# Delta rule: keys' evictions, first state and core scaling as activations on ScalarE

**Profiler page.** The page is one execution under the profiler, slowest core; times in us unless marked ns, Lnnn a source line. Parts: engine busy times, 40 slices in busy tenths (PEclk is TensorE's granted clock), DMA queues, the critical chain, the costliest instruction groups (busy, mean ns, idle before and its releaser), DMA issues. The chain is left out here.

```text
span 2987.8 us, 70058 instructions
## 1 busy us (share of the span) xinstructions
PE 2581.8 (86%) x30022; PEld 1819.9 (61%) x30022; DVE 1906.2 (64%) x2965; ACT 977.9 (33%) x2055; POOL 869.5 (29%) x714
## 2 busy tenths in 40 slices
PE   4789975899999999999999999998967967978998
PEld 2545533566766676667666766676735636865664
DVE  2512236888788878887888788876448334346733
ACT  2221123343444344434443444332010610114631
POOL 0232212442444243424342434242001400002420
PEclk9879997999999999999999999999978956999999
DMA  1314001000010000000000100000022002311001
GB/s 40 71 55 124 0 15 39 19 23 5 27 37 23 5 27 27 23 16 27 27 23 5 38 27 23 5 20 9 28 70 38 2 5 80 111 64 52 1 7 42
DMA packets 49811, 95.53 MB, mean 32 GB/s; under 512 B 10403, under 2 KB 30381, under 8 KB 48822
## 3 DMA queue, kind: packets, MB, share of 16 engines
q1 hardware_dynamic: 47046, 83.73, 9.5%
q0 software_dynamic: 1840, 6.29, 0.8%
q10 hardware_dynamic: 640, 1.32, 0.2%
HBM read 83.55 MB, written 7.77 MB: 31 GB/s over the span
## 5 line engine op out<-in xcount | busy, mean ns | idle before, releaser
L2073 PE MATMUL delta_side<-xnT,delta_w 128*128 128x512 f32 x512 | 255.0, 623 | 11.4 <-DMA delta_cw<-in_l_conv 9.4
L2643 DVE SCALAR_TENSOR_TENSOR delta_conv<-delta_pad,delta_cw,delta_conv 128x1024 f32<-128x1024 f32 x144 | 216.6, 1504 | 1.3
L422 PE MATMUL f_gu<-xnT,f_w 128*128 128x512 f32 (+1 forms) x368 | 170.8, 608 | 26.5 <-DVE f_hid L491 13.8
L1983 POOL TENSOR_TENSOR delta_kqg<-delta_kkq,delta_eg 128x512 f32<-128x512 f32 x96 | 178.7, 1889 | 0.0
L1967 POOL TENSOR_TENSOR delta_decn<-delta_dec,delta_sbeta 128x512 f32<-128x512 f32 x32 | 41.1, 1283 | 449.3 <-ACT delta_dec L2474 449.3
L481 DVE SCALAR_TENSOR_TENSOR f_sig<-f_sig,f_gu 128x512 f32<-128x512 f32 (+1 forms) x46 | 31.6, 687 | 196.8 <-ACT f_sig L449 196.8
L2006 POOL TENSOR_TENSOR delta_conv<-delta_conv,delta_sig 128x1024 f32<-128x1024 f32 x32 | 79.2, 2476 | 267.2 <-ACT delta_sig L2431 267.1
L2417 ACT ACTIVATE delta_pad<-delta_side 128x512 f32<-128x512 f32 x128 | 76.4, 597 | 245.4 <-PE delta_side L2073 245.4
L2073 PEld LDWEIGHTS delta_side<-xnT,delta_w 128*128 128x128 f32 x512 | 87.9, 190 | 92.5 <-issue 75.4
L2096 PE MATMUL delta_side<-xnT,delta_wz 128*128 128x512 f32 x256 | 120.7, 605 | 22.0 <-DVE delta_sz L2661 22.0
L422 PEld LDWEIGHTS f_gu<-xnT,f_w 128*128 128x128 f32 (+1 forms) x368 | 66.4, 189 | 111.9 <-issue 97.7
(11 more groups left out here) (438 smaller groups left out, 6342.3 us busy)
## 6 DMA issues: line engine op xcount, KB each, us to landing
delta_eg<-decay_rows SPq DMA_DIRECT2D x64, 192.0 KB, 3.5
mix_w<-in_l_w SPq DMA_DIRECT2D x16, 768.0 KB, 4.9
delta_w<-in_l_win SPq DMA_DIRECT2D x16, 512.0 KB, 3.8
mix_w<-in_l_w SPq DMA_DIRECT2D x16, 384.0 KB, 5.5
delta_wz<-in_l_win SPq DMA_DIRECT2D x16, 256.0 KB, 4.4
delta_wo<-in_l_wout SPq DMA_DIRECT2D x16, 256.0 KB, 2.6
f_weight<-combine_rows_d POOLq DMA_DIRECT2D x5, 512.0 KB, 36.7
q_rows<-p_out SPq DMA_DIRECT2D x4, 512.0 KB, 2.6
```

Source lines behind the costliest of these rows:

```text
L422: ins = pe.matmul(gu[s % 2][0:n, g, :], w[:, j, k, g, 0:n], C.xnT[:, k, h * 512:(h + 1) * 512], start=(k == 0), stop=(k == KD - 1))
L1983: ins = pool.tensor_tensor(kqg[:, c - 1, :, h:h + 3:2, :], kkq[:, :, c, 1:3, :], eg[:, :, c - 1, None, head_rows(h)].broadcast_to([P, B, 2 ...
L2073: ins = pe.matmul(side[:, h, :], w[:, k, f, :], C.xnT[:, k, half(h)], start=(k == 0), stop=(k == KD - 1))
L2643: ins = dve.scalar_tensor_tensor(out=a, in0=p[:, :, tap:tap + SEQ], scalar=cw[:, f, tap:tap + 1], in1=a, op0=ALU.mult, op1=ALU.add)
```

**Old kernel.**

| what | value |
|---|---|
| median of 3 runs | 2978.72 us (2975.37 to 3008.57) |
| profiled execution, span | 2989.55 us, 2987.8 us |
| busy in 1200 to 1300 us (about one head): PE, DVE, ACT, POOL | 93.51, 83.50, 41.68, 40.53 us |
| clock granted to TensorE there | 1.00 |
| DVE `kd` eviction L2715, 128x512 | 670 ns, 4 per head |
| DVE first state L2739, 128x512 | 675 ns, 2 per head |
| POOL core scaling L2014, 128x512 | 1040 ns, 4 per head |
| POOL addition of a tap term L2006 at 1223.79 us | 2.60 us |
| ACT 128x1024, constant scale (L2442) / scale per row (L2431) | 1053 / 1145 ns |
| ACT 128x512 copy (L2485) | 589 ns |
| ACT 128x128 square (L2501) | 277 ns |

**Reference program.**

```python
S0 = jnp.zeros((Bb, H, dk, dv), jnp.float32)
def step(S, inp):
    q_i, k_i, u_i, w_i, g_i, dm_i = inp
    attn = q_i @ jnp.swapaxes(k_i, -1, -2) * dm_i
    v_new = u_i - w_i @ S
    out = q_i * jnp.exp(g_i)[..., None] @ S + attn @ v_new
    g_last = g_i[..., -1:]
    k_dec = k_i * jnp.exp(g_last - g_i)[..., None]
    S = S * jnp.exp(g_last)[..., None] + jnp.einsum('bhck,bhcv->bhkv', k_dec, v_new)
    return (S, out)
...
x = core.astype(jnp.float32)
var = jnp.mean(x * x, axis=-1, keepdims=True)
x = x * jax.lax.rsqrt(var + EPS) * norm_w
x = x * jax.nn.silu(z.astype(jnp.float32))
return x.reshape(Bb, Ls, VAL_DIM) @ W_out.T
```

**Patch.** The eviction of keys and the first state move from VectorE to ScalarE, and the scaling of the core from GpSimd to ScalarE. Where a product with one factor per row and sequence was a single instruction for four sequences, it becomes four activations of 128x128 with the factor as `scale`. The first state stays two copies of 128x512. VectorE's waits that the moved instructions held go to their successors.

```diff
@@ gpsimd
-            def scale_core(n, c):
-                if valid(n):
-                    core_rs.wait(pool, n, 1)
-                    t = core[n % 2][:, c, :, :]
-                    core_scaled.inc(pool.tensor_tensor(t, t, wide(rs[n % 2][:, c, :]), ALU.mult))
...
                     decay_state(n, 1)
-                    for c in range(NC):
-                        scale_core(n - 1, c)
                     gates(n + 1, 0)
@@ scalar
+            def take_keys(n, pair, u):
+                if valid(n):
+                    c = 2 * pair + u
+                    turned.wait(act, n, 4 * pair + 3 + u)
+                    act.wait_ge(exps_ready, 3)
+                    for b in range(B):
+                        ins = act.activation(kd[:, c, b, :], ring[:, 2, b * P:(b + 1) * P], ACT.Copy,
+                                             scale=chunk(C.bes, n, c)[:, b:b + 1])
+                    kd_taken.inc(ins)
+
+            def first_state(n):
+                if valid(n):
+                    dS_ready.wait(act, n, 1)
+                    for h in range(2):
+                        ins = act.activation(state[1][:, :, h, :], by_seq(gain[:, h, :]), ACT.Copy)
+                    S_ready.inc(ins)
+
+            def scale_core(n, c):
+                if valid(n):
+                    core_rs.wait(act, n, 1)
+                    t = core[n % 2][:, c, :, :]
+                    for b in range(B):
+                        ins = act.activation(t[:, b, :], t[:, b, :], ACT.Copy, scale=rs[n % 2][:, c, b:b + 1])
+                    core_scaled.inc(ins)
...
                     copy(n + 1, 2, 0)
+                    take_keys(n, 0, 0)
                     copy(n + 1, 2, 1)
...
                     copy(n + 1, 3, 0)
+                    take_keys(n, 0, 1)
                     copy(n + 1, 3, 1)
...
                     tanh_z(n - 1, 1, 1)
+                    first_state(n)
                     square(n + 1, 0)
...
                     take_values(n, 1, 1)
+                    scale_core(n - 1, 0)
+                    scale_core(n - 1, 1)
                     norm(n + 1, 0)
                     square(n + 1, 1)
                     if n < 0:
                         decays()
                     invert_round(n, 1, "Y6")
+                    scale_core(n - 1, 2)
+                    scale_core(n - 1, 3)
+                    take_keys(n, 1, 0)
...
                     invert_round(n, 1, "Y8")
+                    take_keys(n, 1, 1)
                     choose(2 * n + 1)
@@ vector: normed
                     kqg_made.wait(dve, n - 1, 3)
+                    if m:
+                        turned.wait(dve, n - 1, 8)
@@ vector
-            def take_keys(n, pair, u):
-
-                if valid(n):
-                    c = 2 * pair + u
-                    turned.wait(dve, n, 4 * pair + 3 + u)
-                    dve.wait_ge(exps_ready, 3)
-                    dve.wait_ge(got, 2)
-                    kd_taken.inc(dve.tensor_tensor(kd[:, c, :, :], by_seq(ring[:, 2, :]), wide(chunk(C.bes, n, c)), ALU.mult))
...
@@ vector: next_state
-                    if c:
-                        S_decayed.wait(dve, n, c)
+                    S_decayed.wait(dve, n, c)
                     for h in range(2):
-                        if c:
-                            ins = dve.tensor_tensor(Sn[:, :, h, :], Sn[:, :, h, :], by_seq(gain[:, h, :]), ALU.add)
-                        else:
-                            ins = dve.tensor_copy(Sn[:, :, h, :], by_seq(gain[:, h, :]))
+                        ins = dve.tensor_tensor(Sn[:, :, h, :], Sn[:, :, h, :], by_seq(gain[:, h, :]), ALU.add)
```

More of the change, by code:

```diff
@@ L2726, in values @@
                     out_ready.wait(dve, n, c)
+                    dve.wait_ge(got, 2)
                     v_ready.inc(dve.tensor_tensor(v1[:, :, :], by_seq(value[:, :]), wide(chunk(C.beta, n, c)), ALU.mult))
@@ L2855, in _ @@
                     gate(n + 1, 0)
-                    take_keys(n, 0, 0)
                     invert_round(n, 0, "X7")
@@ L2866, in _ @@
                     route(even, "inverse")
-                    take_keys(n, 0, 1)
                     convolve(n + 1, 2, 1)
@@ L2889, in _ @@
                     invert_round(n, 1, "PT1")
-                    next_state(n, 0)
                     gate_z(n - 1, 1, 1)
@@ L2913, in _ @@
                     invert_round(n, 1, "X7")
-                    take_keys(n, 1, 0)
                     gate_core(n - 1, 2)
@@ L2921, in _ @@
                     invert_round(n, 1, "XT8")
-                    take_keys(n, 1, 1)
                     add(n - 1, 0)
```

**After the run.** Run time went up by 0.75%.

The changed kernel takes 3001.14 us (median of 5 runs, 2995.81 to 3014.42), the kernel before 2978.27 us (2975.37 to 3008.57) beside it: ratio 1.0075, 95% interval 1.0041 to 1.0108. It is slower by 0.75%.

What follows compares the result with a forecast made beforehand. TensorE was taken as the bound, busy 93.5 of about 100 us per head. Terms -0.65 + 1.5 + 0.3 gave +1.15 us per head, +18 us over 16 heads, lowered to +14: 2993 us, range 2964 to 3014.

Steps and rivals of the forecast that it cites:

- the first state: On ScalarE, ahead of the square of q or k: 1.0 us of added work, 0.3 us lost per head at its sum.
- the busy time taken off: VectorE and GpSimd: relief helps only where VectorE's queue is late for TensorE; pair-1 evictions, first state and GpSimd's scaling gain nothing.
- the saving of the first eviction: VectorE before the gate of z: probably eaten at the router's product, held back by a GpSimd addition of 2.60 us.
- the prediction's 0.65 us: Gain per head at TensorE's wait for the gate of z, counted out of 1.15 us from two key evictions.
- the scalings: Eight core activations on ScalarE ahead of round 7's copy: 0.21 to 0.26 us each, about 1.9 together, 1.5 us lost per head.
- 0.4 us of slack: Between the end of ScalarE's copy for round 7 (1264.55) and the start of round 7 (1264.98): about 0.4 us.
- The sum: Per head: -0.65 + 1.5 + 0.3 = +1.15 us; over 16 heads +18 us, lowered to +14 us.
- The strongest way to the other side: Short activations pipeline at 0.12 us, the copy stays in slack, both key evictions count in full: 2960 us.

**Why the prediction was right in direction and range, and where it missed.**

**The main cause.** Two core scalings on ScalarE, eight activations of 128x128, stand ahead of the eviction that round 7 of the inversion waits for. ScalarE has no gap there, so they delay the eviction by 2.34 us, and TensorE, which waited for nothing there, loses 1.70 us in a head. Over 16 heads that would be 27 us, of which the rest of the change gives 2 back. With the same instructions and only the eviction moved up, ahead of a norm and a square, a head falls from 101.59 to 100.23 us and the kernel takes 2981.5 us, against 2980.0 for the kernel before beside it. With the scaling alone back on GpSimd a head takes 99.90 us and the kernel 2976.8 us, with the scaling alone on ScalarE the kernel takes 3013.5 us. So 1.36 of the 1.69 us between the full change and the change without the scaling are the order on ScalarE; the other 0.33 remain in the better order, 0.27 of them at the transposes of the core, which wait for their scaling.

**Right: nothing is won from the busy time taken off.** VectorE gave up 40 us and GpSimd 63. Of VectorE's share, only the two evictions of pair 0 stood in a queue that TensorE was waiting for; GpSimd's scaling was on no path. The part of the head that holds the evictions of pair 1 takes 18.58 us before and after. With the keys alone on ScalarE a head takes 0.63 us less, where 0.65 was predicted.

**Wrong: where half of that gain went.** The prediction let a GpSimd addition of 2.6 us eat the saving of the first eviction, at the router's product. It did not. That product now starts at 1234.16, just ahead of GpSimd's addition at 1234.34, takes 0.69 us instead of 2.73, and the first step of a convolution behind it takes 2.84 instead of 0.74: the same GpSimd addition now holds up this instruction in place of the product. From the router's tie instruction to its reduction VectorE needed 20.05 us (1216.41 to 1236.46) and needs 18.89 (1226.96 to 1245.85), so up to there both evictions' 1.15 us are saved. Nearly half of that is lost one instruction later: the router's last addition, of 128x8 elements, took 0.17 us and takes 0.72, because it now starts 0.68 us before a GpSimd product of 1.27 us ends, where it started 0.10 us before its end. VectorE's timeline of the kernel before, then VectorE's and GpSimd's of the changed kernel:

```profile
1237.62 0.17 DVE L2820 TENSOR_TENSOR l_combine<-l_combine,delta_part 128x8 f32<-128x8 f32 x1
```

```profile
1234.16 0.69 DVE L2812 TENSOR_TENSOR delta_keep<-delta_keep,delta_p 128x512 f32<-128x512 f32 x1
1234.77 2.84 DVE L2667 TENSOR_SCALAR delta_conv<-delta_pad,delta_cw 128x1024 f32<-128x1024 f32 x1
...
1245.85 1.10 DVE L2833 TENSOR_REDUCE delta_part<-delta_keep 128x8 f32<-128x512 f32 x1
1246.98 0.72 DVE L2837 TENSOR_TENSOR l_combine<-l_combine,delta_part 128x8 f32<-128x8 f32 x1
1247.61 1.21 DVE L2679 SCALAR_TENSOR_TENSOR delta_vT<-delta_sig,delta_conv 128x1024 f32<-128x1024 f32 x1
...
1234.34 2.72 POOL L2006 TENSOR_TENSOR delta_conv<-delta_conv,delta_sig 128x1024 f32<-128x1024 f32 x1 [3.10 <-ACT delta_sig L2423]
1246.39 1.27 POOL L1967 TENSOR_TENSOR delta_decn<-delta_dec,delta_sbeta 128x512 f32<-128x512 f32 x1 [9.33 <-ACT delta_dec L2466]
```

With the two gates of z, which read PSUM, put into that place instead, the addition takes 0.17 us again and the head is 0.42 us shorter (98.99 against 99.42, both with the keys alone on ScalarE). That the prediction's 0.65 us came out is luck: the wrong instruction stood in its sum.

The Trainium skill, page "SBUF — State Buffer", section "Who interferes with whom", says that a VectorE instruction with two SBUF inputs contends with a GpSimd instruction that reads SBUF, that one of `tensor_scalar` can as well, that a reduction does not, and that whoever comes first holds the port for its whole instruction. By that rule the trace agrees on each kind: the addition with two SBUF inputs is held (0.17 to 0.72 us), the `tensor_scalar` too (0.74 to 2.84), the reduction beside the same product is not (1.12 before and 1.10 after, beside it both times), nor is the gate with one input in PSUM (1.28).

**Mis-sized: the scalings.** The prediction put an activation of 128x128 with a value per row at 0.21 to 0.26 us, eight at 1.9, and took off 0.4 us of slack: 1.5 us lost. One takes 389 ns and the next starts 0.29 us after it, eight take 2.34 us. The slack was right: with the scaling alone on ScalarE an undisturbed head loses 1.95 us, 2.34 less 0.4. Within the full change it is 1.70, since TensorE comes to this place 0.27 us late already (0.22 and 0.05) and that hides under the wait.

The Trainium skill, page "ScalarE: Activation LUTs", section "What ACT_TABLE_LOAD costs", gives an activation as 186 ns plus 0.833 ns per element, 93 ns more for a pointer operand, with an overlap of 93 ns: an estimate by it is 386 ns and 293 ns from start to start, and the trace agrees (389 and 2.34 us / 8).

**Mis-sized: the first state.** Predicted 0.3 us lost at the sum of squares, and nothing else. The prediction's own figures, 1.0 us of new work ahead of a square that ended 0.82 us before the sum started, give only 0.18. That place costs 0.20, and 0.22 more come from a gate on VectorE that fell behind GpSimd's decay of the state by 0.03 us and took 2.10 us instead of 1.30. Compared by kernels with it and without it, the first state on ScalarE costs 0.48 us per head (99.90 against 99.42), and there was nothing to win, as TensorE did not wait for VectorE there.

**The sum.** Predicted were -0.65 + 1.5 + 0.3 = +1.15 us per head; measured are -0.62 + 1.70 + 0.21 + 0.22 + 0.05 = +1.56. Times 16 that is 25 us; the medians differ by 22.9. The prediction's 2993 us took some off for the short activations, which was the wrong side: their measured spacing, 0.29 us, was over the range of 0.21 to 0.26 that it had put.

**The strongest way to the other side** was short activations that pipeline at 0.12 us, so that the eviction stays in its slack. They do not: they start 0.29 us apart.

**What to carry to other kernels.**

An engine with 58% idle time (ScalarE was busy for 41.7 of 100 us) can still be the wrong home for an instruction: find, in its own timeline, the stretch without gaps in which the new work lands, and the first thing behind it that the limiting engine waits for. Splitting one wide instruction into four activations with a value per row costs by count, here 0.29 us each at 128x128 in SBUF; put such work behind the eviction that is awaited. And when VectorE's queue moves by half a microsecond, look at which of its instructions with two SBUF operands now falls inside a GpSimd instruction.

**What the runs showed of the hardware.**

- Eight activations of 128x128 from SBUF take 2.34 us, 0.29 each; four of the same shape that read PSUM (the keys) span 1.15 us, which is (1.15 - 0.385) / 3 = 0.255 from start to start.
- An addition of 128x8 elements took 0.72 us instead of 0.17 behind a GpSimd product that it overlaps, and ended 0.04 us after it. In another place a gate that started 0.19 us ahead of a GpSimd instruction took 1.30 us, and 2.10 us when it started 0.03 us behind it.
- With the scaling alone on ScalarE, four of 13 heads show TensorE at half clock (0.50 from 1384 to 1386 us) right after waits of 0.30 and 1.37 us, and take 103.6 instead of 102.0 us. The full change has the same wait of 1.37 us, and its 13 heads average 101.59, with no such loss. Why one kernel falls and the other does not was not tried.
